# A top-p graph layer on one core: where the first step's flag load stands against the next tile's logits

**Profile.** One profiled execution on the slowest core, in us unless ns is written; L12 is line 12 of the kernel. 1 busy time (PEld: TensorE's weight loads), 2 busy tenths in 40 slices (PEclk: granted clock), 3 DMA queues, 4 the chain that ended last, 5 costly groups with the idle time before them and its releaser, 6 DMA issues. The chain is left out here.

```text
span 3286.9 us, 41225 instructions
## 1 busy us (share of the span) xinstructions
PE 2699.0 (82%) x11934; PEld 1277.8 (39%) x11934; DVE 2640.1 (80%) x5234; ACT 1955.5 (59%) x2893; POOL 1497.1 (46%) x1359
## 2 busy tenths in 40 slices
PE   4449897489898989898673849999999999999997
PEld 3314343234343444343331324444444444444443
DVE  5478889888888888888828888888888888888881
ACT  4424342234343434343226849999999999999961
POOL 3425554254555554455310115454545455555554
PEclk9779999799999999999887879999999999999998
DMA  5335664366665666666352102222222222222222
GB/s 191 99 82 136 143 148 121 72 144 146 143 154 137 151 138 152 138 151 138 95 152 104 46 28 81 90 83 90 83 90 83 90 83 92 82 93 83 89 85 74
DMA packets 536966, 359.95 MB, mean 110 GB/s; under 512 B 395854, under 2 KB 419022, under 8 KB 536523
## 3 DMA queue, kind: packets, MB, share of 16 engines
q1 hardware_dynamic: 536650, 356.59, 41.2%
HBM read 188.61 MB, written 79.23 MB: 81 GB/s over the span
## 5 line engine op out<-in xcount | busy, mean ns | idle before, releaser
L1284 PE MATMUL pA<-XA,ring 128*128 128x512 f16 x1352 | 522.3, 386 | 250.0 <-DMA ring<-E 190.9
L910 DVE SCALAR_TENSOR_TENSOR masked<-E,cols 128x3327 bf16<-128x3327 f32 x166 | 619.7, 3733 | 18.0 <-POOL E L560 7.0
L1285 PE MATMUL pA<-XA,ring 128*128 128x512 f16 x1352 | 521.7, 386 | 0.0
L1286 PE MATMUL pA<-XA,ring 128*128 128x512 f16 x1352 | 521.7, 386 | 0.0
L1221 PE MATMUL pZ<-U,xT 128*128 128x512 f32 x832 | 392.1, 616 | 40.0 <-DVEq L1098 36.3
L506 POOL TENSOR_TENSOR AD<-AD 128x512 f16<-128x512 f32 x156 | 226.3, 1451 | 341.9 <-ACT AD L698 341.9
L560 POOL TENSOR_TENSOR E<-masked,E 128x512 f32<-128x512 bf16 (+1 forms) x126 | 133.3, 1098 | 523.3 <-DVEq L1182 523.3
L1260 PE MATMUL pL<-K,qs 128*128 128x512 bf16 (+1 forms) x1092 | 265.0, 378 | 119.2 <-DVE E L899 75.6
L1284 PEld LDWEIGHTS pA<-XA,ring 128*128 128x128 f16 x1352 | 133.9, 99 | 431.0 <-issue 178.8
L899 DVE TENSOR_SCALAR_CACHE_REDUCE E<-pL 128x512 f32<-128x512 f32 (+1 forms) x308 | 192.3, 653 | 112.8 <-PE pL L1260 105.3
L1284 PE MATMUL pR<-XA,ring 128*128 128x512 f16 x676 | 257.9, 381 | 15.5 <-DMA ring<-AD 15.3
(11 more groups left out here) (210 smaller groups left out, 5454.7 us busy)
## 6 DMA issues: line engine op xcount, KB each, us to landing
U<-in_L_gnn_U_dram SPq DMA_DIRECT2D x54, 1024.0 KB, 5.4
rt_dram<-ring SPq DMA_DIRECT2D x156, 256.0 KB, 2.7
U<-rt_dram SPq DMA_DIRECT2D x156, 256.0 KB, 2.7
AD<-in_adj_dram SPq DMA_DIRECT2D x144, 256.0 KB
zt<-h_plus_z SPq DMA_DIRECT2D x52, 256.0 KB, 3.1
h_plus_z<-XN SPq DMA_DIRECT2D x26, 256.0 KB, 2.3
xa_next<-xah SPq DMA_DIRECT2D x26, 256.0 KB, 2.4
h_plus_z<-zt SPq DMA_DIRECT2D x26, 256.0 KB, 2.3
```

Of the source, the lines that this page charges most:

```text
L910: nc.vector.scalar_tensor_tensor(out=choice[:, 0:N], in0=e, scalar=c["t"], in1=e, op0=ALU.is_gt, op1=ALU.mult, accum_out=c["mass"])
L1284: nc.tensor.matmul(acc[:, :], whi, xhi, start=(b == 0), stop=False)
L1285: nc.tensor.matmul(acc[:, :], whi, xlo, start=False, stop=False)
L1286: last = nc.tensor.matmul(acc[:, :], wlo, xhi, start=False, stop=(b == T - 1))
```

**Timings so far.**

- time, median of three runs: 3283.69 us
- the profiled execution's own time: 3288.68 us
- its span in the trace: 3286.9 us
- TensorE busy: 2699.0 us (82%)
- VectorE busy: 2640.1 us (80%)
- ScalarE busy: 1955.5 us (59%)
- GpSimd busy: 1497.1 us (46%)
- step 0, 230 to 1560 us: TensorE, VectorE busy: 1144.49, 1127.91 us of 1330.00
- step 0: VectorE idle before the mask of L1145, 22 times: 84.4 us
- mean granted TensorE clock: 0.941

**Computes.**

```python
# x: (3327, 512), adj: (3327, 3327), h = relu(layernorm(x))
def _adj_from_feats(Xa, W1, W2, W3):
    logits = (Xa @ W1) @ W2 @ (Xa @ W3).T
    order = argsort(-logits, axis=1)
    vals = take_along_axis(logits, order, axis=1)
    csum = cumsum(softmax(vals, axis=1), axis=1)
    k_i = sum(csum < 0.9, axis=1) + 1            # top-p: keep the k_i largest of each row
    ...                                          # all others -inf
    return softmax(masked, axis=1)
R = (adj + I) / rowsum
Xf, Xa, Z = h, h, 0
for s in range(2):                               # "step 0" and "step 1"
    A = _adj_from_feats(Xa, W1, W2, W3)
    Xf = R @ Xf
    Xa = A @ Xa
    Z = Z + (Xf @ U1s[s] + Xa @ U2s[s])
out = x + layernorm(h + Z) * gamma + beta
```

**Modification.** In step 0 the call of `take_logits` moves. It stood between `window` and `threshold`; it now stands inside `any_flag`, behind the operation that writes the integer flag and ahead of a wait for that operation's semaphore and of the load. The drain that stood between the flag and its load in this call is replaced by that semaphore, whose count now runs on from step 0 to step 1.

```diff
                 window(e, i % 2)
-                if logits_of is not None:
-                    take_logits(0, logits_of)
                 threshold()
                 flag_plain()
                 if i >= 2:
                     dve.wait_ge(xnA_made, i - 1)
-                with dve.If(any_flag() != 0):
+
+                def next_logits():
+                    if logits_of is not None:
+                        take_logits(0, logits_of)
+
+                with dve.If(any_flag((i + 1, next_logits)) != 0):
                     count_equals(e)
...
-                with dve.If(any_flag((i + 1, kept)) != 0):
+                with dve.If(any_flag((T + i + 1, kept)) != 0):
```

**After the run.** The edit cost 3.8% of the run time.

The changed kernel takes 3413.57 us (median of four runs, 3403.19 to 3415.63) against 3285.43 us before (3283.23 to 3289.26): 128 us more. The ratio is 1.0377, with a 95% interval of 1.0357 to 1.0397. The profiled execution took 3403.19 us, with a span of 3401.4 us.

The account below looks back on a forecast made before the run. The prediction took VectorE to bound step 0. From 3283.7 us it took 6 us gained at the flag's load and added 2 us for later exponentials, about 3280 us, with a range of 3258 to 3299 us.

Parts of the forecast that it names:

- most weight on no change: Whole kernel: chance 0.42 for a time within 0.2%, against 0.33 for faster and 0.25 for slower.
- VectorE sets the pace of step 0, by itself: Step 0: a tile takes VectorE some 50 us almost without gaps; the one real gap is 3.48 us before the mask.
- The load of the flag is hardly hidden by logits that end with a drain: Gap before step 0's mask: of 3.48 us about 3.2 should stay; 24 tiles by 0.25 us is 6 us gained.
- the sum: Whole kernel: 3283.7 us, less 6 us gained at the flag's load, plus 2 us for the exponentials, about 3280 us.
- TensorE stands longer at the logits and catches up in waits further on, at no cost: Step 0: logits are freed 4.9 us later; TensorE waits longer and catches up in its own later waits; nothing charged.
- The exponentials have 1 us of room, 2 us are charged for it: Step 0: ScalarE's exponentials end near 929.8 us, VectorE's next search begins at 930.8; 2 us taken off the gain.
- The path to slower that the prediction named: Step 0: exponentials reach VectorE 1.2 us late in each of 24 tiles, giving 3307 us; slower overall had chance 0.25.
- The moved operations cost what they cost before: VectorE in step 0: unstated assumption; the prediction said only that the change removes nothing from VectorE but a drain.

**Why the prediction was wrong, point by point.**

It said 3280 us in a range of 3258 to 3299 us, with most weight on no change. The kernel takes 3413.57 us, 128 us more than before.

**VectorE sets the pace of step 0, by itself.** Right for the kernel before (a tile takes 54.3 us, not "some 50"), and this is where the reading stopped too early. It was the pace-setter by a margin of 3.4 us. A second path had only that much room: it leads from VectorE's copy of the logits over TensorE's remaining logits and last group of products, and over ScalarE's fixed order (rows, exponentials, adjacency pieces, query and key rows, high part of the weights), to VectorE's first split of the weights. As a loop it took 20.6 us from the copy to the high part (912.66 to 933.2 us) and 30.1 us from the split to the next copy (936.63 to 966.70 us), 50.7 us against VectorE's 54.05. The move puts the threshold and the flag, 4.9 us, into the second part, and with them the loop is at 55.6 us before anything else. Measured after: 22.6 us (915.91 to 938.50 us), of which 1.6 us more for slower matmuls, and 36.5 us (to 975.05 us), of which 1.5 us more for longer VectorE operations: 59.1 us a tile.

**The load of the flag is hardly hidden by logits that end with a drain.** Right. The gap before the mask is 3.14 us on average over 14 tiles, against 3.63: 0.5 us saved, where the sum had 0.25. The load starts only behind the logits' last drain; in step 1, where an operation of 3.69 us without a drain stands ahead of it, 0.24 us of idle time was left. With the new form alone, and the logits left in their old place, the kernel took 3287.15 us, ratio 1.0007 (0.9985 to 1.0029).

**TensorE stands longer at the logits and catches up in waits further on, at no cost.** This step failed. It counted TensorE's idle time, and not who waits for what TensorE makes behind the logits: ScalarE's wait for `pA` went from 5.76 to 10.81 us. And it took TensorE's speed as fixed. After a wait of 6.53 us in place of 1.52 the granted clock was 0.60 over the logits, and they took 5.32 us for 3.73. With matmuls of no use put into that wait they took 3.74 us again, and the changed kernel went from 3413.57 to 3375.47 us.

**The exponentials have 1 us of room, 2 us are charged for it.** This term was mis-sized, because it looked at one user of ScalarE's work, and at the wrong one. Between 230 and 1540 us the exponentials came late twice, 3.5 us in all. The high part of the weights, last in the same order, came late in 20 of 22 tiles, 47.6 us. The path to slower that the prediction named, exponentials 1.2 us late in each tile and 3307 us, was the right kind at the wrong place. With the high part moved ahead of the query and key rows on ScalarE the changed kernel took 3374.92 us, 39 us less; the same edit in the kernel before cost 11 us.

**The moved operations cost what they cost before.** Not said, but the sum rests on it, and it failed as well. VectorE's busy time grew by 1.7 us a tile with not one operation more (641.66 to 665.53 us in 14 tiles). The largest part is in three operations on one element per partition, `L950` at the end of `window`, and `L965` and `L978` of `threshold`: together 9.4 us in 14 tiles before and 31.2 us after. GpSimd splits the first adjacency pieces (`L506`) at this point of the tile. Before, VectorE copied logits out of PSUM beside these splits, and none of the 39 copies beside a GpSimd operation took more than 0.69 us. After, the copies have moved away and the threshold stands there; `L950` meets the splits more often too, in place of `L944` just ahead of it, which fell from 6.8 to 2.9 us. VectorE, then GpSimd, after:

```profile
907.01 1.05 DVE L950 TENSOR_TENSOR cols<-cols 128x1 f32<-128x1 f32 x1
911.16 0.69 DVE L965 TENSOR_TENSOR cols<-cols,win 128x1 f32<-128x1 f32 x1
912.92 0.83 DVE L978 TENSOR_TENSOR cols<-cols 128x1 f32<-128x1 f32 x1
```

```profile
906.89 1.16 POOL L506 TENSOR_TENSOR AD<-AD,XBf 128x512 f16<-128x512 f32 x1 [1.54 <-ACT XBf L698]
910.68 1.16 POOL L506 TENSOR_TENSOR AD<-AD 128x512 f16<-128x512 f32 x1 [0.74 <-ACT AD L698]
912.58 1.15 POOL L506 TENSOR_TENSOR AD<-AD 128x512 f16<-128x512 f32 x1 [0.74 <-ACT AD L698]
```

Each of the three ends with the GpSimd operation beside it (908.06 and 908.05 us, 911.85 and 911.84, 913.75 and 913.73). The same holds over 14 tiles: 35 of the 42 operations start while `L506` runs, and each of these ends 0.01 to 0.02 us behind it; the other 7 take 0.16 us. Before, 3 of 42 did.

In the other direction VectorE's long operations stretch GpSimd's. The later adjacency pieces hang on ScalarE's work, so they too came 5 us later against the mask. Before, one of their reads ran while VectorE idled in the load; after, it lies on the mask and the first pass (GpSimd's timeline, before and then after):

```profile
922.79 1.16 POOL L506 TENSOR_TENSOR AD<-AD 128x512 f16<-128x512 f32 x1 [8.84 <-ACT AD L698]
926.25 1.16 POOL L506 TENSOR_TENSOR AD<-AD 128x512 f16<-128x512 f32 x1 [2.30 <-ACT AD L698]
```

```profile
927.63 3.53 POOL L506 TENSOR_TENSOR AD<-AD 128x512 f16<-128x512 f32 x1 [13.90 <-ACT AD L698]
931.90 4.28 POOL L506 TENSOR_TENSOR AD<-AD 128x512 f16<-128x512 f32 x1 [0.74 <-ACT AD L698]
```

Both end about 1 us behind the end of VectorE's operation beside them (the mask until 930.1 us, the pass until 935.2 us), as if they began only then. The mask itself got no longer by that: 3.68 us on average against 4.11 before. With these two reads replaced by a fill, which reads nothing, the changed kernel took 3373.88 us, 40 us less, and the kernel before took 11 us less. The Trainium skill, "SBUF — State Buffer", section "Who interferes with whom", says that a VectorE instruction with two SBUF inputs contends with a GpSimd instruction that reads SBUF and not with one that only writes it; the trace agrees: 3.53 and 4.28 us for the reads, 0.52 us for every fill.

The fill does not undo what the move made longer. With it the three small operations still took 31.8 us in 14 tiles; what shrank were other VectorE operations, some of which met GpSimd's reads in the kernel before as well. No run took the reads away from the three small operations.

**Where the 128 us are.** The main cause is that the logits are taken 4.9 us later in each tile, while the load that this was to cover stays. In the profiled executions the 4.9 us that a tile grew, over 14 of them, are:

- 2.3 us of waiting for the high part of the weights (33.9 us in the 14 tiles against 1.2);
- 1.1 us of waiting for slower logits (31.4 us against 16.4);
- 1.7 us of longer VectorE operations;
- 0.3 us of waiting for exponentials;
- less 0.5 us at the load.

Runs show the first two as causes: another order on ScalarE gave 39 us back in the changed kernel and none in the kernel before, and a clock kept up gave 38 us. The third is read from the traces and not tried by itself. The fill instead of GpSimd's two reads gave 40 us, of which 11 us come in the kernel before too. The three edits together gave 114 us: 3300.00 us, ratio to the kernel before 1.0047 (1.0031 to 1.0064). That this is nearly the whole loss is in part a coincidence, since the third edit takes away other collisions than those that the move brought. The edits are not wholly separate in kind either: without GpSimd's two reads VectorE still waited 53.7 us for the high part, and with ScalarE's other order part of the wait turned into longer VectorE operations. With all three a tile takes 54.9 us against 54.3, some 13 us in 24 tiles, about the 14 us that stay: VectorE is busy 1.2 us a tile longer (658.31 us in 14 tiles against 641.66; the three small operations still take 30.8 us against 9.4) and idle 0.6 us less. The extra matmuls were not tried in the kernel before.

**What to carry to other kernels.**

An operation that hands something to another engine can't be moved as filler by its own cost: follow what it releases through the other engines' fixed orders to every later use, and compare the room of the tightest one with the delay. That is not enough by itself: with the logits moved half the way, inside the room of 3.4 us, the kernel still took 62 us more than before. In that trace a longer wait of TensorE lowers its clock in most tiles, and VectorE's same operations take 1.3 us a tile more. So look also at what stood beside the moved work: copies out of PSUM ran beside GpSimd's reads at no cost, and the threshold that took their place did not. To cover a load into a register, the operation behind the flag's write should be a long one with no drain after it and nobody waiting for it. In step 1 such an operation of 3.69 us left 0.24 us of idle time; in step 0 no run tried it.

**What the runs showed of the hardware that was not expected.**

- TensorE's granted clock fell in a wait of 6.5 us inside a loop that is otherwise busy, and came back within the tile: 0.60 over the logits, 1.00 directly after them. With the logits moved half the way, 15 matmuls took 4.85 us in a tile with a wait of 3.34 us, against 3.73 us after a wait of 1.52 us in the kernel before.
- VectorE operations on one element per partition that read two tensors from SBUF took 0.69 to 1.06 us when they started while GpSimd's `L506` ran, and 0.16 us otherwise (`L950`, `L965` and `L978`; the last 0.73 us on average over 14 tiles, 0.16 before). They end 0.01 to 0.02 us behind GpSimd's operation, 35 times out of 35. In the kernel before, copies out of PSUM beside GpSimd's operations kept their 0.69 us. No run took GpSimd's reads away from these operations by themselves.
